# Two edge loops of a graph network: all row gathers on GpSimd, and shorter loops

## The edit

No tile is fetched row by row any more: GpSimd gathers all 1,668 tiles in both layers, and the row DMAs, the copies into the ring and the table of their node numbers are gone. The loops of GpSimd, SyncE, ScalarE and VectorE cover 8 groups in layer 0 and 12 in layer 1, except VectorE's in layer 1, which covers four: its ring slots are computed from the loop counter at run time (quad_slot), where they were constants. Layer 1 has four semaphores for landed gathers in place of twelve, so GpSimd also waits there until the gathers of four groups earlier have landed. The semaphore of linked VectorE instructions is one for each stage in place of one for all. The core of the diff:

```diff
+def quad_slot(t, u, back, ring):
+
+    a, b = (u - back) // FOUR, (u - back) % FOUR
+    quads = ring // FOUR
+    if isinstance(t, int):
+        return FOUR * ((t + a) % quads) + b
+    return FOUR * ((t + a % quads) % quads) + b
...
-def gather_groups(pool, ring, table, G, idx, s_idx, s_read, s_gat, s_go, period=None):
+def gather_groups(pool, ring, table, G, idx, s_idx, s_read, s_gat, s_go):
+
+    marks = len(s_gat)
 
     def step(i, u, t):
         if not inside(i):
             return
-        k = u % ring
-        hand = period is not None and by_hand(u, t, period)
         pool.wait_ge(s_idx, i + 1)
         need(pool, s_read, i - ring + 1)
+        if marks < ring:
+            turn = ring // marks * t + u // marks
+            need(pool, s_gat[u % marks], 16 * GT * turn)
         pool.sem_inc(s_go, 1)
-        for j in range(GT - hand):
-            pool.indirect_dma_start(out=G[:, k, j, :], out_offset=None, in_=table,
-                                    in_offset=bass.IndirectOffsetOnAxis(ap=idx[:, k, j:j + 1], axis=0)
-                                    ).then_inc(s_gat[k], 16)
-    walk(pool, step, period or ring, first=0, drain=0)
+        for j in range(GT):
+            pool.indirect_dma_start(out=G[:, u, j, :], out_offset=None, in_=table,
+                                    in_offset=bass.IndirectOffsetOnAxis(ap=idx[:, u, j:j + 1], axis=0)
+                                    ).then_inc(s_gat[u % marks], 16)
+    walk(pool, step, ring, first=0, drain=0)
...
-            def hand_rows(u, t):
-                if isinstance(t, int) and not 1 <= t < GROUPS // HAND0:
-                    return
-                if u == 0:
-                    need(sp, s_copied, t - 1)
-                if u % 2 == 0:
-                    _, named[0] = nc.values_load_multi_w_load_instructions(
-                        ids[0:1, ds(P * t + BYHAND * u, 2 * BYHAND)], engines=[sp.engine], min_val=0, max_val=NPAD - 1,
-                        skip_runtime_bounds_check_because="the numbers that the gathers use")
-                for r in range(BYHAND):
-                    p = BYHAND * u + r
-                    sp.dma_start(hand[p:p + 1, :], dram["kv"][ds(named[0][BYHAND * (u % 2) + r], 1), :]
-                                 ).then_inc(s_hand[u % 2], 16)
...
-                if inside(i):
-                    hand_rows(u, t)
 
             for h in range(RING0 // FOUR):
                 load_rows(FOUR * h, h, FOUR)
-            walk(sp, step, HAND0, first=0, drain=0, peel=2)
+            walk(sp, step, RING0, first=0, drain=0)
...
-            gather_groups(pool, RING0, dram["kv"], G, idx, s_idx, s_vx, s_gat, s_go, HAND0)
+            gather_groups(pool, RING0, dram["kv"], G, idx, s_idx, s_vx, s_gat, s_go)
...
-                    indices(i + RING0, u % RING0)
-                    keep_own(i + NEAR, (u + NEAR) % RING0, 2 * t + (u + NEAR) // RING0)
-                if u == COPY0_AT and by_hand(HAND0 - 1, t, HAND0) and inside(i):
-                    for k in range(2):
-                        act.wait_ge(s_hand[k], 16 * P // 2 * t)
-                    act.wait_ge(s_vx, HAND0 * t + HAND0 - RING0)
-                    nc.scalar.copy(G[:, RING0 - 1, GT - 1, :], hand[:, :]).then_inc(s_copied, 1)
+                    indices(i + RING0, u)
+                    keep_own(i + NEAR, (u + NEAR) % RING0, t + (u + NEAR) // RING0)
...
-            walk(act, step, HAND0, first=0, drain=0)
+            walk(act, step, RING0, first=0, drain=0)
...
-                    dve.wait_ge(s_gat[u % RING0], 16 * gathers_of(t, u, RING0, HAND0))
-                    if by_hand(u, t, HAND0):
-                        dve.wait_ge(s_copied, t)
+                    dve.wait_ge(s_gat[u], 16 * GT * (t + 1))
...
-            walk(dve, step, HAND0, first=-4, drain=4)
+            walk(dve, step, RING0, first=-4, drain=4)
...
-        s_gat = [sem(f"s_gat1_{k}") for k in range(RING1)]
+        s_gat = [sem(f"s_gat1_{k}") for k in range(FOUR)]
...
-            walk(sp, step, HAND1, first=0, drain=0, peel=2)
...
+            walk(sp, step, RING1, first=0, drain=0)
...
-            gather_groups(pool, RING1, dram["h1"], G, idx, s_idx, s_sum, s_gat, s_go, HAND1)
+            gather_groups(pool, RING1, dram["h1"], G, idx, s_idx, s_sum, s_gat, s_go)
...
-                if u == COPY1_AT and by_hand(HAND1 - 1, t, HAND1) and inside(i):
-                    act.wait_ge(s_hand[0], 16 * HAND_EVEN1 * t)
-                    act.wait_ge(s_hand[1], 16 * (P - HAND_EVEN1) * t)
-                    act.wait_ge(s_sum, HAND1 * t + HAND1 - RING1)
-                    nc.scalar.copy(G[:, RING1 - 1, GT - 1, :], hand[:, :]).then_inc(s_copied, 1)
...
-            walk(act, step, HAND1, first=0, drain=7)
+            walk(act, step, RING1, first=0, drain=7)
...
-            block_9_back = BlockNumbers(nc, dve, blkid, HAND1, IDS1, -9)
+            block_9_back = BlockNumbers(nc, dve, blkid, FOUR, IDS1, -9)
+
+            def in_slot(ring, t, u, back):
+                return ring[:, ds(quad_slot(t, u, back, RING1), 1)]
...
-                nc.vector.scalar_tensor_tensor(sums, sums, corr[:, (u - 9) % RING1, h:h + 1],
+                nc.vector.scalar_tensor_tensor(sums, sums, in_slot(corr, t, u, 9)[:, :, h],
                                                S_ps[h // HALF][:, h % HALF, :], ALU.mult, ALU.add).then_inc(s_acc, 1)
 
-            def cosines(u, a, b):
+            def cosines(u, t, a, b):
+                rows = in_slot(G, t, u, 0)
                 for j in range(a, b):
                     last = nc.vector.scalar_tensor_tensor(prod[:, j * P:(j + 1) * P],
                                                           Q_ps[u % 2][:, j * P:(j + 1) * P],
-                                                          G[:, u % RING1, j, D + 1:TW], G[:, u % RING1, j, 0:D], ALU.mult,
+                                                          rows[:, 0, j, D + 1:TW], rows[:, 0, j, 0:D], ALU.mult,
...
-                    dve.wait_ge(s_gat[u % RING1], 16 * gathers_of(t, u, RING1, HAND1))
-                    if by_hand(u, t, HAND1):
-                        dve.wait_ge(s_copied, t)
+                    dve.wait_ge(s_gat[u], 16 * GT * (t + 1))
...
-                    w, v = (u - 4) % RING1, (u - 4) % SOON
-                    before = 0.0 if isinstance(i, int) and i == 4 else tops[:, (u - 5) % RING1, UPG - 1, 1:2]
+                    now, v = in_slot(tops, t, u, 4), (u - 4) % SOON
+                    before = 0.0 if isinstance(i, int) and i == 4 else in_slot(tops, t, u, 5)[:, :, UPG - 1, 1]
                     dve.wait_ge(s_gmax, i - 3)
                     need(dve, s_newtop, i - 4)
                     units = slice(UPG * (i - 4), UPG * (i - 3)) if isinstance(i, int) else ds(UPG * (i - 4), UPG)
-                    nc.vector.tensor_tensor_scan(tops[:, w, :, :].rearrange("p u k -> p (u k)"),
+                    nc.vector.tensor_tensor_scan(now.rearrange("p o u k -> p (o u k)"),
...
-                    nc.vector.tensor_tensor(hot[:, u % RING1, :, :], under(loc_b[:, ds(GT * i, GT)], P),
+                    nc.vector.tensor_tensor(in_slot(hot, t, u, 0).rearrange("p o e j -> p (o e) j"), under(loc_b[:, ds(GT * i, GT)], P),
                                             iota_j[:, :, :], ALU.is_equal).then_inc(s_hot, 1)
-            walk(dve, step, HAND1, first=0, drain=9)
+            walk(dve, step, FOUR, first=0, drain=9, peel=RING1 // FOUR)
```

More of the change, by code:

```diff
@@ L62 @@
 RING0 = 8
-RING1 = 12
 NEAR = 4
@@ L69 @@
 FILL_STEP = (N - SLABS * P) // (P - 1)
+RING1 = 12
 SOON = 4
@@ L74 @@
 QUADS = -(-GROUPS // FOUR)
[L75 to L83, removed]
 PART = 7
@@ L108, with __init__ @@
 class Chain:
-    def __init__(self, eng, links):
-        self.eng, self.links = eng, links
+    def __init__(self, eng, semaphore):
+        self.eng, self.semaphore, self.count = eng, semaphore, 0
     def __call__(self, instruction):
-        self.links["count"] += 1
-        instruction.then_inc(self.links["semaphore"], 1)
-        self.eng.wait_ge(self.links["semaphore"], self.links["count"])
+        self.count += 1
+        instruction.then_inc(self.semaphore, 1)
+        self.eng.wait_ge(self.semaphore, self.count)
 def over(ap, n):
@@ L138, in sem @@
             return ctx.enter_context(nc.semaphore(name))
-        iota, ident, x_sb, q_sb, s_go = mem["iota"], mem["ident"], mem["x"], mem["q"], mem["go"]
+        iota, ident, x_sb, q_sb = mem["iota"], mem["ident"], mem["x"], mem["q"]
         h_sb = mem["h"][:, 0:NBLK * D].rearrange("p (t f) -> p t f", f=D)
@@ L224, in sort_and_project @@
         s_filled = sem("s_filled")
+        s_shifted = sem("s_shifted")
+        s_v = sem("s_v")
         s_prep = sem("s_prep")
@@ L258, in sort_and_project @@
         s_scat = [sem("s_scat0"), sem("s_scat1")]
+        s_go = sem("s_go")
         s_mean = sem("s_mean")
@@ L634, in _ @@
             lsr = ALU.logical_shift_right
-            link = Chain(dve, mem["links"])
+            link = Chain(dve, s_v)
```

(102 more changed lines are left out.)

1 line of the change is left out of this document (removed).

## The computation

```python
# layer 0 (8 heads of 16): q, k, v are projections of the normed nodes
att = jnp.clip(jnp.einsum('ehd,ehd->eh', qE, kE), -10.0, 10.0)
expAtt = jnp.exp(att)
attNorm = jax.ops.segment_sum(expAtt, rows, num_segments=nvar)[rows]
resE = ((expAtt / (attNorm + 1e-08))[..., None] * vE).reshape(evar, d_model)
res = jax.ops.segment_sum(resE, rows, num_segments=nvar)
...
# layer 1: cosine of the two ends, softmax over the edges of a row
alpha = jnp.sum(x[row] * x[col], axis=1) / (norm[row] * norm[col]) * beta[0]
amax = jax.ops.segment_max(alpha, row, num_segments=num_nodes)
alpha = jnp.exp(alpha - amax[row])
alpha = alpha / jax.ops.segment_sum(alpha, row, num_segments=num_nodes)[row]
out = jax.ops.segment_sum(alpha[:, None] * x[col], row, num_segments=num_nodes)
```

## Baseline

| what | us |
| --- | --- |
| time before, median of 3 runs (5063.19 to 5064.52) | 5063.81 |
| the profiled execution's own time | 5062.36 |
| its span | 5060.6 |
| VectorE busy | 4111.5 (81%) |
| TensorE matmuls busy | 3826.3 (76%) |
| GpSimd busy | 3367.8 (67%) |
| ScalarE busy | 2451.1 (48%) |
| first to last gather of layer 0 (starts) | 687.2 to 2796.9 |
| first to last gather of layer 1 (starts) | 2928.6 to 4998.0 |

### Its profile

The page is one execution under the profiler, slowest core; times in us unless marked ns, Lnnn a source line. Parts: engine busy times, 40 slices in busy tenths (PEclk is TensorE's granted clock), DMA queues, the critical chain, the costliest instruction groups (busy, mean ns, idle before and its releaser), DMA issues. The chain is left out here.

```text
span 5060.6 us, 118004 instructions
## 1 busy us (share of the span) xinstructions
PE 3826.3 (76%) x22945; PEld 3244.9 (64%) x22946; DVE 4111.5 (81%) x12176; ACT 2451.1 (48%) x8557; POOL 3367.8 (67%) x3426
## 2 busy tenths in 40 slices
PE   5999967777777777777777168778778878777776
PEld 1788855555555556655656157777777777777775
DVE  7999978888888888888888767777777777777776
ACT  3999931111111111111111656766776776777774
POOL 0233357777777777777777067777777777777773
PEclk7999977777777776777777578898888898988987
DMA  2000024433443344444444042222222222222222
GB/s 49 14 24 24 22 75 118 117 117 118 119 118 117 118 120 117 118 116 120 117 117 120 17 85 70 67 70 67 67 67 69 68 69 67 67 70 67 69 68 54
DMA packets 211652, 414.52 MB, mean 82 GB/s; under 512 B 69399, under 2 KB 103640, under 8 KB 211068
## 3 DMA queue, kind: packets, MB, share of 16 engines
q0 software_dynamic: 135184, 326.41, 24.6%
q1 hardware_dynamic: 74048, 79.04, 5.2%
q10 hardware_dynamic: 1836, 4.03, 0.3%
HBM read 363.52 MB, written 42.48 MB: 80 GB/s over the span
## 5 line engine op out<-in xcount | busy, mean ns | idle before, releaser
L892 POOL DMA_INDIRECT h_rows<-h_table,idx_ring x1652 | 1566.9, 948 | 634.2 <-issue 485.1
L892 POOL DMA_INDIRECT kv_rows<-kv_table,idx_ring x1643 | 1610.2, 980 | 507.7 <-issue 470.1
L1132 PE MATMUL psum<-vx,hot 128*128 128x136 f32 x3336 | 811.1, 385 | 431.9 <-DVE acc L1165 421.1
L1132 PEld LDWEIGHTS psum<-vx,hot 128*128 128x128 f32 x3336 | 627.3, 259 | 598.6 <-DVE acc L1165 570.8
L1080 ACT ACTIVATE vx<-clip 128x32 f32<-128x32 f32 x417 | 95.6, 229 | 1720.2 <-DVE clip L1209 1720.2
L1628 DVE SCALAR_TENSOR_TENSOR h_sb<-h_sb,corr,psum 128x129 f32 x1668 | 582.6, 349 | 409.6 <-PE psum L1586 177.7
L1121 PE MATMUL psum<-q_sb,hotT 128*128 x3336 | 673.5, 364 | 73.7 <-issue 39.1
L1121 PEld LDWEIGHTS psum<-q_sb,hotT 128*128 128x128 f32 x3336 | 572.3, 259 | 207.9 <-issue 207.9
L1576 PE MATMUL psum<-ident,hotl 128*128 128x128 f32 x1668 | 311.7, 318 | 448.4 <-DVE highs L1654 445.5
L1165 DVE TENSOR_TENSOR acc<-acc,psum 128x136 f32 x1668 | 488.7, 293 | 163.4 <-issue 39.0
L1633 DVE SCALAR_TENSOR_TENSOR prod<-psum,h_rows 128x128 f32<-128x128 f32 x1668 | 512.0, 344 | 80.2 <-DMA h_rows<-h_table,idx_ring 75.1
(11 more groups left out here) (225 smaller groups left out, 5771.8 us busy)
## 6 DMA issues: line engine op xcount, KB each, us to landing
hand<-kv_table SPq DMA_DIRECT2D x3200, 1.0 KB
hand<-h_table SPq DMA_DIRECT2D x2048, 0.5 KB
own_rows<-own SPq DMA_DIRECT2D x104, 256.0 KB, 2.9
own<-own_rows SPq DMA_DIRECT2D x104, 256.0 KB
h_rows<-h_table,idx_ring POOLq DMA_INDIRECT x1652
kv_rows<-kv_table,idx_ring POOLq DMA_INDIRECT x1643
kv_table<-kv SPq DMA_DIRECT2D x21, 256.0 KB, 2.2
out<-q_sb SPq DMA_DIRECT2D x2, 1536.0 KB
```

What stands on the lines that cost most here:

```text
L892: pool.indirect_dma_start(out=G[:, k, j, :], out_offset=None, in_=table, in_offset=bass.IndirectOffsetOnAxis(ap=idx[:, k, j:j + 1], axis=0 ...
L1132: last = nc.tensor.matmul(S_ps[j // HALF][:, j % HALF, :], hot[:, k, j * P:(j + 1) * P], vx[:, k, j, :], start=True, stop=True)
```

## On the chip

New time over old: 1.0323, so slower.

The changed kernel takes 5226.85 us (median of 8 runs, 5223.89 to 5229.82) beside 5063.23 us before (8 runs): a ratio of 1.0323, 95% interval 1.0312 to 1.0335. It is slower by 164 us. The profiled execution took 5225.1 us, its span is 5223.4 us.

What follows compares the result with a forecast made beforehand. The prediction took GpSimd's gathers to bound both layers: 5063.8 us before, plus 52 for the added gathers, less 20 for the shorter loops, gave 5096 us, with a range of 5045 to 5170.

Steps and rivals of the forecast that it cites:

- The gathers set the pace, and 41 more of them cost 52 us: Both layers: GpSimd's gathers bound; 25 more in layer 0 and 16 in layer 1 add 52 us.
- Half the length takes VectorE's stall out of layer 0, worth about 20 us: Layer 0: half-length loop bodies may lose VectorE's 2.93 us stall and shorten gathers; taken as about -20 us.
- the row DMAs, which the forecast held to give nothing back: The removed row DMAs and copies were off the path, so removing them gains nothing.
- The step that failed: Layer 1: about 12 more register operations put 0.7 us on VectorE's 4.24, under the gathers' 5.0; a few us allowed.
- The other tail of the forecast: Layer 1: VectorE slowed past 5.0 us a group, some 40 to 100 us more; no chance of its own given.
- The forecast's best case: Both layers: stalls vanish and every gather runs at 1.25 us, for about 5052 us; no chance of its own given.

## Review

### Why the prediction was wrong

The forecast was 5096 us, in a range from 5045 to 5170; the kernel took 5226.85. The main cause is in layer 1: VectorE pauses for 1.55 us at the end of each four-group iteration, TensorE stands idle meanwhile and then runs at a lower clock, and VectorE, slower than before, waits for it. With products added that only keep TensorE busy, the kernel took 5070.4 us, so that loop's whole loss of 156 us was gone.

**The gathers set the pace, and 41 more of them cost 52 us: right for layer 1, and right in layer 0 only together with the next point.** With VectorE's loop of layer 1 put back to 24 groups and constant slots, the changed kernel took 5070.6 us, and layer 1 2088.9 us between its first and last gather beside 2069.4 before: 20 us for 16 gathers, as forecast. What the change costs apart from VectorE's layer 1 loop is thus about 10 us (5070.58 beside 5060.67 for the kernel before), where 32 us were forecast (52 for the gathers less 20 for the loops).

**Half the length takes VectorE's stall out of layer 0, worth about 20 us: right in kind, too small.** VectorE had stood still for 2.93 us once in every 16 groups of layer 0; that stall vanished, the mean gather fell from 980 to 954 ns, and layer 0 became 11 us shorter where 25 more gathers alone had been put at +32: a gain of 43 us. With VectorE's loop of layer 0 alone put back to 16 groups, the stall returned and layer 0 took 24 us more; the other 19 us were not traced to one part of the change (the row DMAs, which the forecast held to give nothing back, are one candidate). The profile counts packets of the DMA queue for instructions, and these fell from 553 to 36 with the change; with the loop of layer 0 alone put back there were 156. The Trainium skill, "Runtime: NRT & Kernel Launch", section "Instruction fetch mechanics", says that a taken branch whose target is outside the two pages held makes the engine wait for a fetch; the stalls and the packets go together here (layer 1's loop of 12 groups: 227 packets and stalls of about 4.8 us), though no run shows a page.

**The step that failed: VectorE, with computed slots, stays "just under the 5.0 of the gathers" in layer 1, and costs a few us.** With them and the four-group loop it cost 156 us (5226.85 - 5070.58), nearly the whole loss of 164. The forecast added to VectorE's 4.24 us a group 0.7 us for about 12 register operations. About 7 more came (14.8 a group after, 7.3 before, over 3100 to 4900 us), most of 93 ns where 57 had been assumed; a group without long waits takes 4.46 us, 0.22 more than before, so this term was large enough. Put at nothing, without a reason, were two others. The end of each iteration, now after every fourth group, adds a pause of 1.55 us. That much would still have fitted: 4.46 + 1.55 / 4 = 4.85 us a group, beside the gathers' 5.01. But in the pause TensorE stands idle for 2.60 us, its granted clock falls to 0.56 over the next group (mostly 1.2 GHz, where 1.00 is 2.4), and that group's products take 5.70 instead of 3.31 us; VectorE then waits 0.80 and 1.08 us for them. So four groups take 21.53 us where 16 gathers take 20.05, and 100 such iterations lose 148 us.

**What shows the chain.** With six products a group added on TensorE that nobody reads, and the computed slots and the pause left as they were, the granted clock was 0.98 and not 0.84, layer 1's gathers took 2091.5 us (20.06 for four groups), and the kernel took 5070.4 us: with the clock up, VectorE's slower loop costs nothing beside the gathers. With constant slots for two of the five rings, and the four-group loop kept with a pause of 1.24 us, it took 5099.0 us. So the loss needs the clock that falls after the pause, and most of it also needs VectorE slowed by its computed slots; four groups an iteration with all slots constant were not tried. Before, the clock also fell after pauses (mean 0.88 in layer 1, 0.84 after), but VectorE, at 4.24 us a group, caught up, and the gathers set the pace.

**The rival, that the ends of the iterations are the cause by themselves, fell:** with the added products on TensorE the pauses stayed (1.58 and 1.69 us) and the loss was gone. That 12 groups an iteration took 5291.9 us with computed slots and 5123.6 with constant ones says nothing on it, because with 12 groups and computed slots VectorE's pauses were fewer but longer, 207.2 us in all beside 168.7. The other tail of the forecast, "VectorE slowed past 5.0 us a group in layer 1, some 40 to 100 us more", is what came, by a route that it had not named, and larger. The mistake behind it was to set VectorE's instructions against the gathers' pace, engine by engine: the wait for TensorE was in the profile of before (VectorE's sums stood 177.7 us behind TensorE, and 251.9 after), and nothing was put down for its growth. The forecast's best case has a slip in its sum that bears on nothing here: 5063.8 + 4170 - 4180 is 5054 us, not 5052.

### What to carry to other kernels

When an engine's slack is worked out, take it over a whole iteration, with its pauses and with what those pauses do to the other engines, and not from an undisturbed group. A pause of one engine that leaves TensorE idle can be paid a second time as its lower clock; whether it is, can be tested by giving TensorE products that nobody reads. Slots computed at run time put register operations in front of the instructions that use them; a ring whose length equals the loop's keeps them constant.

### What else the runs showed

The same loop of layer 1 took 2295.6 us instead of 2235.4 when only VectorE's code ahead of it, in layer 0, was longer. In each iteration VectorE then stood 0.18 us more before one instruction (18.3 us in 100 times) and waited 43 us more for TensorE in all (322.4 us from 3000 us on, not 279.4); the granted clock was 0.81 over 3100 to 4900 us, not 0.84. The two together are the 60 us. That the place of the code in memory does this was not tried.

A longer loop was not worse in order of its length: with constant slots, 24 groups an iteration took 5070.6 us and 12 took 5123.6, with stalls of up to 4.1 us and of about 4.8 us. With half as many iterations VectorE's idle time of this kind was half as long, 80.8 us beside 161.9 from 3000 us on; that this is all, is only argued.
